# Attention stage of a decoder layer: routing spread over other slots, one scatter per slot, second norm applied by the scalar engine, products with V one block behind

## What was changed

`choose` is cut into four parts, and `choose`, `share_out`, `place`, the exponential of the gap and the rank job go to other slots of the chunk; VectorE's routing work comes behind its norm work in a slot. The eight scatters of a chunk, issued one behind the other in the first slot of a later chunk, are issued one in each of eight slots. The masks on V are set one at a time in slots 2, 6 and 7 of the chunk before they are needed. The second norm is applied by ScalarE as `x * rstd + (-mean * rstd)`, with the small product from VectorE (`shift`); before, VectorE applied it. The products with V run one block behind the turns (`products`). The jobs `OUT` and the copy `head_out` move back by a slot. Place for the new small tile `nmr2` and its semaphore is left out of the diff here.

```diff
--- before.py
+++ after.py
@@ -726,7 +726,7 @@
     HT = 2 * TI
     TOTAL = HT * NC
     HALVES = 2 * NC
-    FIRST, LAST = -2 * HT, TOTAL + 2 * HT + 1
+    FIRST, LAST = -2 * HT, TOTAL + 4 * HT
     P_RING, T_RING = 3, 3
     START, ANGLES = -HT, -HT - 3
 
@@ -794,9 +796,10 @@
     N_ANGLE, N_K, N_CONST = 16 * 2, 16 * (3 + REP * KD), 16 * 12
     LN, ROPE = 2 * TI + 1, 6
 
-    jobs_at = [[("XT", 0, 1), ("XT", 1, 1)], [("Q", 0, 1)], [("Q", 1, 1), ("NT", 0, -2)], [("NT", 1, -2)],
-               [("LG", 0, -2)], [("OUT", 0, -1)], [("OUT", 1, -1), ("QT", 0, 1)],
-               [("QT", 1, 1), ("RK", 0, -2)]]
+    jobs_at = [[("XT", 0, 1), ("XT", 1, 1)], [("Q", 0, 1)], [("Q", 1, 1), ("NT", 0, -2)],
+                [("NT", 1, -2), ("RK", 0, -3)], [("LG", 0, -2)], [], [("OUT", 0, -1), ("QT", 0, 1)],
+                [("OUT", 1, -1), ("QT", 1, 1)]]
+    CHOOSE_AT, SHARE_AT, PLACE_AT, GAP_AT, SCATTER_AT = (22, 22, 24, 24), 26, 27, 25, 28
 
     def jobs(g):
         return [(kind, g // HT + ahead, i) for kind, i, ahead in jobs_at[g % HT] if 0 <= g // HT + ahead < NC]
@@ -805,12 +808,25 @@
 
     def wait_emptied(eng, kind, c, i=0):
         eng.wait_ge(emptied, nth[kind, c, i] + 1)
+
+    ROPE_AT = (3, 3, 4, 4, 5, 5)
+
+    def chunk_at(g, offset):
+        c = (g - offset) // HT
+        return c if (g - offset) % HT == 0 and 0 <= c < NC else None
 
     def units(g):
         half, at = g // TI, g % TI
         found = [(half - 2, 4)] if at == 0 else [(half - 1, 0), (half - 1, 1)] if at == 1 else [(half - 1, at)]
         return [(h, u) for h, u in found if 0 <= h < HALVES]
 
+    def products(g):
+        half, at = g // TI, g % TI
+        found = [(half - 2, 3)] if at == 0 else [(half - 2, 4)] if at == 1 else \
+            [(half - 1, 0), (half - 1, 1)] if at == 2 else [(half - 1, 2)]
+        return [(h, u) for h, u in found if 0 <= h < HALVES]
+
+    MASK_AT = (2, 2, 6, 6, 7)
     VALUES_AT = [START + n for n in range(V_FILLS)]
 
     def step_of(g):
@@ -876,12 +892,15 @@
     def pool_program(pool):
         tt = nc.gpsimd.tensor_tensor
 
+        def mask_value(b, u):
+            pool.wait_ge(v_evac, (b * UNITS + u) // 2 + 1)
+            v = v_all[:, b, u, :].rearrange("p (a h d) -> p a h d", a=2, d=HD)
+            tt(v, v, v_mask[:, u, :].unsqueeze(1).unsqueeze(3).to_broadcast([P, 2, HP, HD]),
+               ALU.mult).then_inc(v_masked, 1)
+
         def mask_values(b):
             for u in range(UNITS):
-                pool.wait_ge(v_evac, (b * UNITS + u) // 2 + 1)
-                v = v_all[:, b, u, :].rearrange("p (a h d) -> p a h d", a=2, d=HD)
-                tt(v, v, v_mask[:, u, :].unsqueeze(1).unsqueeze(3).to_broadcast([P, 2, HP, HD]),
-                   ALU.mult).then_inc(v_masked, 1)
+                mask_value(b, u)
 
         def normalise(g):
             pool.wait_ge(recip_done, g + 1)
@@ -911,15 +930,15 @@
                    lambda: tt(half(q_rot, 1), rope_a[:], rope_b[:], ALU.add))[k]()
             ins.then_inc(rope_step, 1)
 
-        def scatter(c):
-            pool.wait_ge(placed, c + 1)
-            if c == 0:
-                pool.wait_ge(blanked, 16 * 3)
-            for k in range(2):
-                for i in range(TI):
-                    nc.gpsimd.indirect_dma_start(
-                        out=slots, out_offset=bass.IndirectOffsetOnAxis(ap=pos_u[:, c % 2, k, i:i + 1], axis=0),
-                        in_=rec[:, c * TI + i, k, :], in_offset=None).then_inc(scattered[c % 2], 16)
+        def scatter(c, n):
+            k, i = n // TI, n % TI
+            if n == 0:
+                pool.wait_ge(placed, c + 1)
+                if c == 0:
+                    pool.wait_ge(blanked, 16 * 3)
+            nc.gpsimd.indirect_dma_start(
+                out=slots, out_offset=bass.IndirectOffsetOnAxis(ap=pos_u[:, c % 2, k, i:i + 1], axis=0),
+                in_=rec[:, c * TI + i, k, :], in_offset=None).then_inc(scattered[c % 2], 16)
 
         def slot(g):
             c, q = g // HT, g % HT
@@ -930,17 +949,22 @@
                 mask_values(0)
             if 0 <= g - 1 < TOTAL:
                 normalise(g - 1)
-            if 0 <= c + 1 < NC and q in (3, 4, 5):
-                for k in (2 * (q - 3), 2 * (q - 3) + 1):
-                    rope(c + 1, k)
+            if 0 <= c + 1 < NC:
+                for k in range(ROPE):
+                    if q == ROPE_AT[k]:
+                        rope(c + 1, k)
             if 0 <= c < NC and q == 1:
                 pool.wait_ge(xn_ready, TI * c + TI)
                 tt(xa[c % X_RING][:], xa[c % X_RING][:], bo_bc[:].unsqueeze(1).to_broadcast([P, TI, DM]),
                    ALU.add).then_inc(bo_added, 1)
-            if q == 0 and c >= 0 and c % CB == 0 and c // CB + 1 < NBR:
-                mask_values(c // CB + 1)
-            if q == 0 and 0 <= c - 3 < NC:
-                scatter(c - 3)
+            if c >= 0 and c % CB == CB - 1 and c // CB + 1 < NBR and q in MASK_AT:
+                for u in range(UNITS):
+                    if q == MASK_AT[u]:
+                        mask_value(c // CB + 1, u)
+            for n in range(2 * TI):
+                k = chunk_at(g, SCATTER_AT + n)
+                if k is not None:
+                    scatter(k, n)
         return slot
 
     def act_program(act):
@@ -950,6 +974,12 @@
             a.activation(rstd[:], rstd[:], ACT.Ln).then_inc(log, 1)
             act.wait_ge(log, c + 1)
             a.activation(rstd[:], rstd[:], ACT.Exp, scale=-0.5).then_inc(ready, 1)
+
+        def apply(c, out, nmr, rstd, nmr_ready, ready):
+            act.wait_ge(nmr_ready, c + 1)
+            for i in range(TI):
+                a.activation(out[:, i, :], xa[c % X_RING][:, i, :], ACT.Identity, bias=nmr[:, i:i + 1],
+                             scale=rstd[:, i:i + 1]).then_inc(ready, 1)
 
         def exps(g):
             act.wait_ge(max_done, g + 1)
@@ -991,7 +1021,7 @@
             c, q = g // HT, g % HT
             if g == START + 1:
                 keys_and_angles()
-            if g % TI == 1 and 0 <= g // TI - 2 < HALVES:
+            if g % TI == 2 and 0 <= g // TI - 2 < HALVES:
                 head_out(g // TI - 2)
             if 0 <= g < TOTAL:
                 exps(g)
@@ -1013,11 +1043,17 @@
                     if i == 0 and k:
                         act.wait_ge(lg_done, k)
                     a.activation(xn2T[:, i, :], job_bank, ACT.Copy).then_inc(emptied, 1)
-            if q == 6 and 0 <= c - 2 < NC:
-                act.wait_ge(gap_ready, c - 1)
-                a.activation(gap[:, c % 2, :], gap[:, c % 2, :], ACT.Exp).then_inc(gap_exp, 1)
+            k = chunk_at(g, GAP_AT)
+            if k is not None:
+                act.wait_ge(gap_ready, k + 1)
+                a.activation(gap[:, k % 2, :], gap[:, k % 2, :], ACT.Exp).then_inc(gap_exp, 1)
             if q == 0 and 0 <= c - 2 < NC:
                 root(rstd2, ln2, log2, c - 2, rstd2_ready)
+            if q == 1 and 0 <= c - 2 < NC:
+                if c - 2 >= 2:
+                    act.wait_ge(xn2_kept, 16 * (c - 3))
+                    act.wait_ge(nt_done, KD * (c - 3))
+                apply(c - 2, xn2s[:, c % 2, :, :], nmr2, rstd2, nmr2_ready, xn2_ready)
             if q == 6 and 0 <= c + 2 < NC:
                 root(rstd1, ln1, log1, c + 2, rstd1_ready)
         return slot
@@ -1076,6 +1112,11 @@
                 v.tensor_scalar(out[:, i, :], xa[c % X_RING][:, i, :], mv[:, i, 0:1], rstd[:, i:i + 1],
                                 ALU.subtract, ALU.mult).then_inc(ready, 1)
 
+        def shift(c, out, mv, rstd, rstd_ready, ready):
+            dve.wait_ge(rstd_ready, c + 1)
+            v.scalar_tensor_tensor(out=out[:], in0=mv[:, :, 0], scalar=-1.0, in1=rstd[:],
+                                   op0=ALU.mult, op1=ALU.mult).then_inc(ready, 1)
+
         def recip(g):
             dve.wait_ge(exp_done, g + 1)
             v.reduce_sum(total[:, g % 2, :], probs_of(g), AXX).then_inc(sum_done, 1)
@@ -1110,19 +1151,22 @@
         def by_token(t):
             return t.rearrange("p e i -> p i e")
 
-        def choose(c, k):
-            if k == 0:
+        def choose(c, part):
+            k = part // 2
+            if part == 0:
                 wait_emptied(dve, "LG", c)
-            then(v.reduce_max(best[:, k, :], by_token(lg[:]), AXX))
-            then(v.tensor_tensor(cand[:], lg[:], over_e(best[:, k, :]), ALU.is_equal))
-            then(v.scalar_tensor_tensor(out=cand[:], in0=cand[:], scalar=-float(E), in1=over_i(index_past),
-                                        op0=ALU.mult, op1=ALU.add))
-            then(v.tensor_reduce(pick[:, k, :], by_token(cand[:]), AXX, ALU.min))
-            then(v.tensor_tensor(one[:, k, :, :], over_i(index), over_e(pick[:, k, :]), ALU.is_equal))
-            if k == 0:
+            if part % 2 == 0:
+                then(v.reduce_max(best[:, k, :], by_token(lg[:]), AXX))
+                then(v.tensor_tensor(cand[:], lg[:], over_e(best[:, k, :]), ALU.is_equal))
```

(43 more changed lines are left out.)

## The computation

```python
x = x + mamba(layernorm(x))                      # selective state-space scan, ED 512, N 16
x = x + cross_attention(layernorm(x), ctx, pos)  # 16 heads of 16, RoPE on q, 77 context rows per batch
x = x + moe(layernorm(x))                        # 8 experts, 2 per token, F 1024, exact gelu

# cross attention
q = rope((query @ Wq.T + bq).reshape(B, T, 16, 16), pos)
k = (ctx @ Wk.T + bk).reshape(B, M, 16, 16); v = (ctx @ Wv.T + bv).reshape(B, M, 16, 16)
out = einsum("bhtm,bmhd->bthd", softmax(einsum("bthd,bmhd->bhtm", q, k) / 4), v)
out = out.reshape(B, T, 256) @ Wo.T + bo

# mixture of experts
probs = softmax(x @ gate_w.T); topw, sel = top_k(probs, 2); topw = topw / sum(topw)
out[t] = sum over the two experts e of topw * (up * gelu(gate)) @ down_w[e].T
```

## The kernel as it stood

| | |
|---|---|
| time, median of 3 runs | 2091.55 us (2085.13 to 2096.99) |
| profiled execution | 2098.59 us, span 2096.8 us |
| PE busy | 1888.3 us (90%) |
| DVE busy | 1171.4 us (56%) |
| ACT busy | 1088.2 us (52%) |
| POOL busy | 1099.6 us (52%) |

### Its profile

One profiled execution on the slowest core, in us unless ns is written; L12 is line 12 of the kernel. 1 busy time (PEld: TensorE's weight loads), 2 busy tenths in 40 slices (PEclk: granted clock), 3 DMA queues, 4 the chain that ended last, 5 costly groups with the idle time before them and its releaser, 6 DMA issues. The chain is left out here.

```text
span 2096.8 us, 29458 instructions
## 1 busy us (share of the span) xinstructions
PE 1888.3 (90%) x10630; PEld 1529.4 (73%) x10630; DVE 1171.4 (56%) x1784; ACT 1088.2 (52%) x2125; POOL 1099.6 (52%) x807
## 2 busy tenths in 40 slices
PE   6889999999999999888888884699999999999998
PEld 2667777777776777776655653588888888888897
DVE  4899898999899988856765663011111111111111
ACT  3898989898989898826655551111111111111111
POOL 1687878787878787736566653222223232322121
PEclk8999999999999999999998996799999999999999
DMA  4021211121211114000120010974444444343441
GB/s 123 27 62 41 61 51 61 51 62 51 62 51 62 41 62 119 13 25 30 41 50 23 21 41 20 346 231 138 113 139 111 141 111 141 108 144 106 138 149 16
DMA packets 98163, 177.27 MB, mean 85 GB/s; under 512 B 24227, under 2 KB 68643, under 8 KB 87764
## 3 DMA queue, kind: packets, MB, share of 16 engines
q1 hardware_dynamic: 82308, 156.63, 22.2%
q0 software_dynamic: 15712, 18.76, 5.5%
HBM read 152.88 MB, written 22.82 MB: 84 GB/s over the span
## 5 line engine op out<-in xcount | busy, mean ns | idle before, releaser
L318 POOL TENSOR_TENSOR m_hc_ring<-m_h_ring,m_c_bc 128x1024 f32<-128x1024 f32 x256 | 606.1, 2374 | 128.9 <-DVE m_h_ring L479 110.6
L1584 PE MATMUL e_ps<-e_xT,e_w 128*128 128x256 f32 (+1 forms) x2560 | 501.3, 357 | 0.8 <-ACT e_xT L1511 0.8
L1584 PEld LDWEIGHTS e_ps<-e_xT,e_w 128*128 128x128 f32 x2560 | 441.1, 191 | 51.4 <-issue 1.1
L1495 POOL DMA_INDIRECT out<-e_y,e_who x71 | 113.4, 1597 | 557.0 <-DVE e_y L1547 459.7
L570 PEld LDWEIGHTS m_ps<-m_ident,m_bxT 128*128 128x128 f32 x2048 | 235.2, 141 | 216.0 <-DVE m_h_ring L479 102.8
L363 ACT ACTIVATE m_a_ring<-m_delta,m_negA 128x512 f32<-128x512 f32 x512 | 365.7, 715 | 39.9 <-DVE m_h_ring L479 39.5
L570 PE MATMUL m_ps<-m_ident,m_bxT 128*128 128x128 f32 x2048 | 321.1, 280 | 67.5 <-DVE m_h_ring L479 61.9
L375 ACT ACTIVATE m_bxT<-m_uT,m_bT 128x512 f32<-128x512 f32 x512 | 364.0, 711 | 0.0
L1538 DVE TENSOR_TENSOR e_hT<-e_gact,e_ps 128x512 f32<-128x512 f32 x142 | 97.7, 688 | 462.3 <-ACT e_gact L1520 462.3
L479 DVE TENSOR_TENSOR_SCAN m_h_ring<-m_a_ring,m_carry,m_ps 128x512 f32<-128x512 f32 x256 | 316.6, 1266 | 27.8 <-ACT m_a_ring L363 13.2
L479 DVE TENSOR_TENSOR_SCAN m_h_ring<-m_a_ring,m_ps 128x512 f32<-128x512 f32 x256 | 303.6, 1207 | 35.3 <-PE m_ps L570 12.0
(11 more groups left out here) (192 smaller groups left out, 2070.7 us busy)
## 6 DMA issues: line engine op xcount, KB each, us to landing
e_w<-in_gate_up_w SPq DMA_DIRECT2D x80, 1024.0 KB, 6.9
m_c_bc<-c_rows SPq DMA_DIRECT2D x32, 1024.0 KB, 6.0
e_w<-in_down_w SPq DMA_DIRECT2D x8, 1024.0 KB
m_x_in<-in_x SPq DMA_DIRECT2D x8, 512.0 KB, 5.8
m_x_res<-in_x SPq DMA_DIRECT2D x8, 512.0 KB, 6.9
x<-m_x_res SPq DMA_DIRECT2D x8, 512.0 KB, 2.9
t_xa<-x SPq DMA_DIRECT2D x8, 512.0 KB
out<-t_xa SPq DMA_DIRECT2D x8, 512.0 KB, 2.9
```

Of the source, the lines that this page charges most:

```text
L318: p.tensor_tensor(hc_ring[:, k % HC, :, :], h_ring[:, n % 2, e:e + 2, :], c_bc[:, n, :].unsqueeze(1).to_broadcast([P, 2, CT]), ALU.mult).t ...
L1495: nc.gpsimd.indirect_dma_start(out=out, out_offset=bass.IndirectOffsetOnAxis(ap=who[:, tile:tile + 1], axis=0), in_=y[:, s % 2, i, :], in_ ...
L1584: last = t.matmul(gu_bank(s, g, which)[:, f * wide:(f + 1) * wide], w1[:, s % W1_RING, c, lo:lo + P], xT[:, s % 2, c, 0:wide], start=(c == ...
```

## Timing with the edit

Change in run time: -1.5%.

The changed kernel takes 2060.02 us (median of 4 runs, 2058.12 to 2061.02), beside 2090.24 us for the kernel before. The ratio is 0.9852 with a 95% interval of 0.9823 to 0.9882: 1.5% faster. The profiled execution took 2061.02 us, with a span of 2058.8 us against 2096.8 us. The two profiled executions are not equally typical: that of the kernel before is the slowest on record, 8.4 us above its median, at a mean granted clock of 0.968, where others near the median have 0.970 to 0.973. So 38 us between the traces stand for 30 us between the times.

A forecast was written before the change was run, and what follows sets the result against it. The prediction took TensorE as closest to full in attention, its idle time bounding any gain. It subtracted 14 us for later products and 4 us from routing: 2091.5 - 18 = 2074 us, range 2058 to 2091.

The forecast's parts named there:

- the main term: Attention, TensorE's idle time before the products with V: 6.4 us in 80 us, at most 24 us, of which 14 us kept.
- The scatters: Routing in attention: spreading each chunk's eight scatters removes a mostly hidden delay; 0.5 us a chunk, including VectorE's part, 4 us over eight.
- the calmer VectorE: VectorE in attention: counted together with the spread scatters in 0.5 us a chunk, 4 us over eight.
- on the path that is nothing: Second norm's four operations moved to ScalarE: 8 x 1.4 = 11 us off one engine, about as much onto another, no gain.
- The forecast way to a slower end: VectorE's small product waits for ScalarE's root at the first block's end; 2 to 3 us a chunk, ending near 2098 us.
- The ceiling: TensorE in attention: its 13 us of idle time in 80 us is all that a better order can win.
- The end of the stage: Last routing chain behind attention: keeps its steps, so its length stays within 2 us.
- 60% of one wait is kept: Attention: some freed wait returns before the scores or turns, so 60% of 24 us is kept, 14 us.

## Review

### Why the prediction was right in direction and range, and how its sum was wrong

**The cause.** The change makes the kernel 1.5% faster (2060.0 against 2090.2 us), and in the traces all of it comes from the loop of 64 slots in attention, 308.0 us before and 269.3 us after. Three parts of the change are needed for it together: products with V one slot behind the turns (the text ahead calls it a block), scatters spread over eight slots, and routing moved to other slots. Taking any one of them back out of the changed kernel costs about 20 us: 2080.5 us with the products put back, 2080.2 us with the scatters in a batch, 2080.2 us with the routing at its old distances. In the kernel before, spreading the scatters alone gave 2078.1 us, later products alone 2093.0 us, and the two together 2093.1 us, against 2087.7 us for the kernel before on the same chip. Each part takes away one hold on TensorE, and while another is left, much of what is won is lost again there. The three costs add up to 60 us, twice the gain, because they overlap: they are not shares of it.

**The products with V: the right wait, but not worth its idle time alone.** The prediction took the 6.4 us of idle time in 80 us in front of the products as the main term and kept 14 us of it. The wait did vanish. Put back into the changed kernel, it came to 16.3 us in 200 us, in 16 waits of about 1 us, and cost 20.5 us in the whole. But alone in the kernel before the same step made the kernel 5.3 us slower: TensorE then waited 11.0 us in 200 us for normalisations that stood behind the batch of scatters, and VectorE 18.5 us for the same. So the term was too large for the step alone and too small for the step in company; a sum of separate terms had no place for that.

**The scatters: mis-sized.** The prediction gave 0.5 us a chunk, 4 us in all, because the matmul behind a batch showed 1.85 us of idle that the profile put down to VectorE. With the scatters spread alone the kernel took 2078.1 us, 9.5 us less by the medians; a batch put back into the changed kernel cost 20 us. There the first three chunks, which have no batch, took the same 98.3 us, and the next four over 6 us more each. What the one row didn't show is what the late GpSimd does afterwards: its piled-up normalisations, bias addition and rotary products come without a gap and hold VectorE. In that kernel one small product of 64 numbers a partition took 3.68 us on VectorE and 3.0 us on average, against 0.35 us in the changed kernel, and TensorE waited 8.4 us behind such products in 200 us.

**The routing in other slots: left out of the sum.** The prediction named "the calmer VectorE" and gave it no term of its own. Before, the choice of the experts ran in the slots in which GpSimd does the rotary products, and the ranks were the last job of the slot in which VectorE also measures and applies a norm. With the routing put back, two of the choice's operations took 956 and 862 ns on average and not 192 and 387 ns, and TensorE waited 15.0 us in 200 us for VectorE's evacuation of the output projection, against 0.3 us in the changed kernel. The cost was 20 us. The run moves the choice, the shares, the positions, the ranks and the first scatter at once, so how the 20 us divide between them stays open.

**The second norm on ScalarE: "on the path that is nothing" was wrong, by a little.** With it back on VectorE the kernel took 2065.6 us, 5.6 us more. The reasoning by busy time (11 us off one engine, as much on another) misses where the operations stand: in the slot of GpSimd's normalisation and bias addition they took 871 ns each on average and not about 410. Most were not slowed: in five of the chunks one operation of four took 2.4 to 2.5 us, the others 0.4. In the changed kernel ScalarE takes 657 ns for one on average and never over 666 ns. (The 1.4 us a chunk behind the 11 us stand in no row; four operations of 0.41 us are 1.6 us.) The forecast way to a slower end, VectorE waiting for ScalarE's root at the end of the first block, came to 1.0 us in 200 us and didn't matter.

**The hold.** Between VectorE and GpSimd it is seen in single instructions: in the kernel with later products and spread scatters, one operation of the second norm began at 1096.41 us and ended at 1100.10 us, just behind two GpSimd operations (1096.42 to 1097.64 and 1097.59 to 1099.94 us). The Trainium skill, SBUF — State Buffer, section Who interferes with whom, says that VectorE in a mode with two ports, or with two inputs in SBUF while GpSimd reads SBUF, shares a port pair with GpSimd and that the later of the two is blocked entirely. The trace agrees that the operation is stopped and not slowed: 3.69 us where it needs 0.41 us, with its end just behind GpSimd's. It goes beyond the rule in length, since the end of the first GpSimd operation didn't free VectorE. That the shared ports are the cause rests on this rule and on the ends that coincide, which they do in all 119 operations held for over 0.7 us in the traces; no run takes the ports away.

**Where the hold stands counts, not how much of it there is.** Summed over the loop, the time by which VectorE's operations exceed the shortest of their kind is 15 us before and 16 us after. In the changed kernel one comparison of the choice, 0.19 us at its shortest, takes 2.53 us at 1065.08 us. What is gone is TensorE's wait behind them: its wait for VectorE's evacuation of the output projection, 4.9 us in 200 us before and 15.5 us with spread scatters and later products alone, is 0.3 us in the changed kernel.

**The ceiling and the clock.** The prediction held TensorE's idle time to be all that a better order can win. In the loop it was 41.2 us before and 20.6 us after, so idle time gives only 20.6 of the 38.7 us. The other 18.1 us are busy time of TensorE for the same matmuls, 266.8 us before and 248.7 us after, and the prediction had no term for it. A part of it is the clock, which stood at the lower of its two levels, 1.2 and 2.4 GHz, for 27 us of the loop before (954 to 958, 1077 to 1084, 1104 to 1118 and 1149 to 1152 us) and for 3 us after. A matmul of the scores took 721 ns there and 428 ns at full clock. By these figures the low stretches cost about 10 us before and 1 us after, an estimate. Each of the four began while TensorE was waiting, in waits of 1.6, 2.7, 3.1 and 1.9 us; but waits of 1.9 us at 1190 us and of 2.6 us at 1230 us were followed by none, so no rule can be read off. In the changed kernel with the products put back, where TensorE's wait comes in 16 short pieces, the loop has no such stretch; with the batch or the routing put back it has 27 us of them again, which by the same estimate is some 9 us of each cost. No run holds the clock fixed. What shortens the rest of the busy time is open.

**The end of the stage: kept within 2 us, by luck.** From the last normalisation to the first instruction of the experts it grew from 78.2 to 79.6 us. But two effects of several us cancel there. With the routing put back this stretch took 73.4 us in the changed kernel, so moving the routing to later slots costs 6 us at the end; with later products alone it took 72.5 us in the kernel before, so another part had made it shorter.

**The total.** 18 us were forecast and 30 us measured, within the range of 2058 to 2091 us and close to its lower edge. That the direction came out is in part luck: the two steps that carried the forecast, later products and spread scatters, make the kernel 5.5 us slower when nothing else is changed, and the gain hangs on the routing, which had no term. The rule of thumb that 60% of one wait is kept and the rest comes back elsewhere fails here, because the change also removes the elsewhere. The masks on V one at a time and VectorE's new order inside a slot (routing behind the norms) were not tried alone. The kernel with only spread scatters and later products took 2093.1 us, and the changed kernel with only the routing put back 2080.2 us; the norm accounts for some 6 of these 13 us, if its price is the same in both, and what the masks and the order give is open.

### What to carry to other kernels

When several engines go round in one loop, waits in series hide each other: price a part of a change once added alone to the old kernel and once taken out of the new one, and expect different answers. An engine that is 60% busy by the page can still be the hold, if its small operations stand beside the long ones of an engine that shares a port with it; look for small operations whose mean is far above their best, and move them to other slots or to ScalarE. Read such a mean by its single instructions: here one operation in several was stopped for 2 to 4 us and the rest ran at their best. A batch of short issues on GpSimd cost less here by its own 10 us than by the crowd of delayed work behind it. Idle time is not the ceiling of a gain: here nearly half came off the busy time of the engine with the most work, and half-clock stretches that began in its waits were a part of that.

### What the runs showed of the hardware that was not expected

- VectorE was held across several GpSimd instructions that followed without a gap, and not only to the end of the one that was running: 3.69 us over two of them, and 3.68 us over three in the kernel with the batch put back. It isn't so every time: in the changed kernel the comparison at 1065.08 us ended at 1067.61 us, between two mask products of GpSimd that follow without a gap.
- Spreading the same eight scatters made the norm on VectorE slower, from 511 to 762 ns an operation, although GpSimd had no more work. During a batch GpSimd issued scatters in that slot, and the operations beside them were short; with the batch gone its reads of SBUF stood there.
- An indirect scatter of one record for each of 128 partitions holds GpSimd for 0.98 us with 0.30 us to the next in a batch; spread, each takes 1.01 us and has about 0.16 us of idle in front of it.
- TensorE's granted clock fell to half inside waits of 1.6 to 3.1 us in the kernel before and stayed there for 3 to 14 us; 16 waits of about 1 us in 200 us were followed by no such stretch.
